# Edge bias of the second row tile moved into the heads' block, token normalisation shared by two engines

## The diff under test

The edges, the mask and the bias of row tile 1 leave the projection block; in the heads' block ScalarE makes its edges after the steps of heads 1 and 2 of row tile 0, VectorE its mask after head 2, and GpSimd its bias as the first thing it does. Of every four token tiles ScalarE now normalises the first two and VectorE the last two, each with a semaphore of its own; VectorE does it between the high and the low part of the k weights, and in the second half ahead of the high part of the q weights. The filler transposes ahead of the first k tile go from eight to four.

```diff
@@ heads_project, gpsimd
-            for g in range(2):
-                bias.make_bias(pool, g)
+            bias.make_bias(pool, 0)
@@ heads_project, scalar
-                for t in range(j * HT, (j + 1) * HT):
+                for t in range(j * HT, j * HT + HT // 2):
                     act.activation(z[:, t, :], x_tok[:, t, :], ACT.Identity, bias=ln_c[:, 2, t:t + 1],
-                                   scale=ln_c[:, 1, t:t + 1]).then_inc(z_done, 1)
+                                   scale=ln_c[:, 1, t:t + 1]).then_inc(z_done_a, 1)
...
-                if tile in (("Q", 1, 0), ("Q", 1, 1)):
+                if tile == ("Q", 1, 0):
                     for part in range(2):
-                        bias.make_edges(act, tile[2], part)
+                        bias.make_edges(act, 0, part)
@@ heads_project, tensor
-                    pe.wait_ge(z_done, 2 * tile[1] + 2)
+                    pe.wait_ge((z_done_a, z_done_d)[tile[1] % 2], HT // 2 * (tile[1] // 2 + 1))
...
                             shift_columns(1)
-                            keep_busy(8)
+                            keep_busy(4)
@@ heads_project, vector
+            def normalise(j):
+
+                dve.wait_ge(rstd_done, j + 1)
+                for t in range(j * HT + HT // 2, (j + 1) * HT):
+                    dve.tensor_scalar(z[:, t, :], x_tok[:, t, :], ln_c[:, 1, t:t + 1], ln_c[:, 2, t:t + 1], ALU.mult, ALU.add)\
+                       .then_inc(z_done_d, 1)
...
             high_weights(1)
+            normalise(0)
             low_weights(1)
             statistics(1)
...
                     dve.wait_ge(gain_made, 1)
+                    normalise(1)
                     high_weights(0)
...
-                if tile in (("Q", 1, 0), ("Q", 1, 1)):
-                    bias.make_mask(dve, tile[2])
+                if tile == ("Q", 1, 0):
+                    bias.make_mask(dve, 0)
@@ heads_attend, gpsimd
+            bias.make_bias(pool, 1)
             pool.wait_ge(w_in, 16 * 2)
@@ heads_attend, scalar
-                if h in (1, 2) and 1 <= g < T - 1:
+                if h in (1, 2) and g < T - 1:
                     bias.make_edges(act, g + 1, h - 1)
@@ heads_attend, vector
-                if h == 2 and 1 <= g < T - 1:
+                if h == 2 and g < T - 1:
                     bias.make_mask(dve, g + 1)
```

More of the change, by code:

```diff
@@ L979, in heads_project @@
         names = ("vec_in bv_in ready vec_turned col_made gain_made wide_made shift_qk shift_v by_dim_made sum_made ordered qk_bias_made v_bias_made "
-                 "w_scaled w_high w_split full high low stat_part stats_done rstd_part rstd_done z_done")
+                 "w_scaled w_high w_split full high low stat_part stats_done rstd_part rstd_done z_done_a z_done_d")
         (vec_in, bv_in, ready, vec_turned, col_made, gain_made, wide_made, shift_qk, shift_v, by_dim_made, sum_made, ordered, qk_bias_made, v_bias_made,
-         w_scaled, w_high, w_split, full, high, low, stat_part, stats_done, rstd_part, rstd_done, z_done) = (sem(n) for n in names.split())
+         w_scaled, w_high, w_split, full, high, low, stat_part, stats_done, rstd_part, rstd_done, z_done_a, z_done_d) = (sem(n) for n in names.split())
         x_loaded = [sem(f"x_loaded{j}") for j in range(XQ)]
```

## What the kernel has to compute

```python
nx = _ln(x, ln1_g, ln1_b)
q = (nx @ wq + bq).reshape(b, s, H, HD).transpose(0, 2, 1, 3)
k = (nx @ wk + bk).reshape(b, s, H, HD).transpose(0, 2, 1, 3)
v = (nx @ wv + bv).reshape(b, s, H, HD).transpose(0, 2, 1, 3)
adjf = adj_matrix.astype(jnp.float32)
bias = jnp.where(adj_matrix > 0, 0.1 * edge_attr_matrix * adjf, -jnp.inf)[:, None]
scores = jnp.einsum('bhqd,bhkd->bhqk', q, k) / np.sqrt(HD) + bias
attn = jax.nn.softmax(scores, axis=-1)
out = jnp.einsum('bhqk,bhkd->bhqd', attn, v)
...
x1 = residual + (out @ wo + bo)
```

## Baseline

| what | value |
|---|---|
| time, median of 3 (range) | 500.86 us (500.42 to 501.47) |
| profiled execution, its own time | 500.16 us |
| its span on the slowest core (all cores) | 498.4 us (491.0 to 498.4) |
| TensorE, VectorE, ScalarE, GpSimd busy, share of the span | 90%, 72%, 55%, 34% |
| granted TensorE clock, mean of the slowest core | 0.964 |

### Its profile

How to read it: one execution, slowest core, us unless ns; L and a number is a source line. 1 busy time by engine, 2 the same in 40 slices (tenths; PEclk the granted TensorE clock), 3 DMA queues, 4 the chain that set the end, 5 groups by cost and what they waited for, 6 DMA issues and landing times. The chain is left out here.

```text
span 498.4 us, 9819 instructions; the slowest of 8 cores (491.0 to 498.4 us)
## 1 busy us (share of the span) xinstructions
PE 449.8 (90%) x3788; PEld 395.5 (79%) x3788; DVE 358.0 (72%) x737; ACT 276.5 (55%) x474; POOL 167.6 (34%) x271
## 2 busy tenths in 40 slices
PE   5994999999999997999899884999999999899994
PEld 5792777888788776798888883889988899888983
DVE  5464989999999974956356876467865778568783
ACT  3333988898889785636064651344444545445550
POOL 3011041110111100320001754326783178813886
PEclk9697899999999998999999996999999999999999
DMA  6289801101119101000076421300000000000001
GB/s 165 79 180 193 176 34 43 45 2 44 45 31 277 44 3 33 0 2 0 1 211 266 128 104 35 94 1 1 0 1 1 2 1 1 0 1 3 21 23 42
DMA packets 17966, 29.08 MB, mean 58 GB/s; under 512 B 3448, under 2 KB 13056, under 8 KB 17920
## 3 DMA queue, kind: packets, MB, share of 16 engines
q1 hardware_dynamic: 17904, 28.46, 20.8%
q10 hardware_dynamic: 16, 0.00, 0.0%
HBM read 21.11 MB, written 1.05 MB: 44 GB/s over the span
## 5 line engine op out<-in xcount | busy, mean ns | idle before, releaser
L1507 DVE CUSTOM_DVE_ANT_0 heads_score<-heads_ps_s,bias_bias 128x1024 f32<-128x1024 f32 x64 | 77.8, 1217 | 13.0 <-PE heads_ps_s L1406 13.0
L1348 ACT ACTIVATE heads_prob<-heads_score,heads_row_min 128x1024 f32<-128x1024 f32 x64 | 73.5, 1149 | 18.2 <-DVE heads_row_min L1507 16.5
L1432 PEld LDWEIGHTS heads_ps_t<-ident,heads_prob 128*128 128x128 f32 x512 | 59.1, 142 | 22.0 <-ACT heads_prob L1348 9.5
L1432 PE MATMUL heads_ps_t<-ident,heads_prob 128*128 128x128 f32 x512 | 69.3, 278 | 6.4 <-ACT heads_probT L1354 2.5
L374 PE MATMUL att_ps_o<-att_v_hi,att_prob_hi 128*128 128x258 f32 x192 | 56.4, 294 | 3.8 <-DVE att_y L552 2.1
L344 ACT ACTIVATE att_prob<-att_ps_t 128x512 f32<-128x512 f32 x48 | 26.1, 596 | 56.0 <-PE att_ps_t L446 55.8
L931 POOL TENSOR_TENSOR bias_bias<-bias_bias,bias_edges 128x1024 f32<-128x1024 f32 x8 | 19.1, 2385 | 105.5 <-DVE bias_bias L917 105.5
L375 PE MATMUL att_ps_o<-att_v_lo,att_prob_hi 128*128 128x258 f32 x192 | 54.3, 283 | 0.0
L275 POOL TENSOR_TENSOR att_prob_lo<-att_prob,att_prob_hi 128x256 fp32r<-128x256 f32 x48 | 34.8, 747 | 57.6 <-ACT att_prob_hi L349 57.6
L376 PE MATMUL att_ps_o<-att_v_hi,att_prob_lo 128*128 128x258 f32 x192 | 54.2, 282 | 0.0
L1406 PE MATMUL heads_ps_s<-k_stack,q_stack 96*128 96x512 f32 x128 | 46.8, 449 | 6.3 <-PEq L954 5.9
(11 more groups left out here) (318 smaller groups left out, 1157.3 us busy)
## 6 DMA issues: line engine op xcount, KB each, us to landing
bias_bias<-adj SPq DMA_DIRECT2D x8, 512.0 KB, 3.3
dir_adj_sb<-adj_turned SPq DMA_DIRECT2D x8, 512.0 KB, 4.8
mask<-adj SPq DMA_DIRECT2D x4, 1024.0 KB, 7.1
k_stack<-mask SPq DMA_DIRECT2D x6, 512.0 KB, 8.3
q_stack<-mask SPq DMA_DIRECT2D x6, 384.0 KB, 7.5
mask<-L_gnn_w SPq DMA_DIRECT2D x2, 1024.0 KB, 9.8
x_a<-x SPq DMA_DIRECT2D x4, 256.0 KB, 5.3
out<-x_a SPq DMA_DIRECT2D x8, 128.0 KB, 1.7
```

The source lines that it names most:

```text
L1348: act.activation(prob[n % 2][:], score[n % 3][:], ACT.Exp, bias=row_min[n % 3][:], scale=-1.0, accum_out=sums[g % 3][:, h:h + 1]).then_inc ...
L1432: mm = pe.transpose(bank("turn", n, k)[:, c * P:(c + 1) * P], prob[n % 2][:, at:at + P], ident[:])
L1507: dve.tensor_tensor_reduce(score[n % 3][:], ps_s[n % 2][:], bias.bias[g % 2][:], 1.0, 3.0e38, ALU.add, ALU.min, row_min[n % 3][:]).then_in ...
```

## Measured

New time over old: 0.9956, so close to no change.

The changed kernel took 497.94 us (median of 20; 497.36 to 501.13), the kernel before 500.43 us beside it (median of 20). The ratio is 0.9956, with a 95% interval of 0.9942 to 0.997, or about 2.2 us. The range given, 495.9 to 499.7 us, holds it.

What follows compares the result with a forecast made beforehand. The barrier between projections and heads, held by the second row tile's bias, was taken as the bound where the change acts. Terms: -3.4 + 0.9 - 0.2 - 0.4 = -3.1 us, so 497.8 us, range 495.9 to 499.7.

Steps and rivals of the forecast that it cites:

- 3.4 us off the barrier: Between projections and heads: the second row tile's bias, ending at 45.04 against 41.64 us, leaves the path, saving 3.4 us.
- 0.9 us back in the heads: First heads: ScalarE's 1.14 us, with VectorE's 0.69 beside it, mostly comes back as the engines have little room; costs 0.9 us.
- 0.2 us from the clock at the start of the heads: First head steps: idling about 2.5 us instead of 5.86 may keep the clock up, giving up to 1 us; 0.2 counted.
- 0.4 us from the front: Front: four of eight filler transposes go, half of 1.95 us; VectorE's later split takes part back, leaving 0.4 us gained.
- The feared delay of the first projection: Front: VectorE falls 2 us behind, the first projection starts later; with other losses about 502 us; chance of slower 0.05.

## Review

### Why the prediction was right

The main cause is that the second row tile's bias no longer holds the barrier between the projections and the heads. In the kernel before, GpSimd ended its subtraction for that bias 3.4 us after VectorE's last split (the low part of the last operand), which was the projections' own last work. With the bias move as the only edit, the stretch from the start of that split to the first scores fell from 5.1 us to 1.67, and the mean core ended 2.70 us earlier (2.03 to 3.37). With the new front as the only edit, the stretch stayed at 5.1 us and the mean core ended 0.49 us later (from 0.26 earlier to 1.25 later): no gain that can be seen. The kernel with both parts has a ratio of 0.9956, about 2.2 us.

- **3.4 us off the barrier.** Exact: the stretch fell from 5.10 to 1.71 us in the mean of the cores.
- **0.9 us back in the heads, since ScalarE and VectorE are full there.** Right in size; the price is paid on VectorE. Between its fifth and its sixth score lie 2.69 us in the mean of the cores (2.58 to 2.85) instead of 1.74, which is 0.94 us: VectorE makes the mask in 0.69, after waiting 0.14 to 0.41 us for ScalarE's second half of the edges. Nothing of it is won back, since from the sixth score to the last scores every core of both kernels took 122.4 to 122.5 us. A kernel that makes the same bias earlier in the projection block, behind the first tile's, had the same short barrier and kept the 1.74 us.
- **0.2 us from the clock at the start of the heads.** The size fits, the reason given does not. The prediction thought that a shorter idle stretch might keep the clock up. It fell all the same, but the low stretch was 6.8 us on every core instead of 10.2 on seven of eight. From the first scores to VectorE's fifth score the heads took 8.35 us instead of 8.56. Single cores before the change differ by more (8.28 to 8.87), and why the low stretch was shorter is not shown.
- **0.4 us from the front.** This term was wrong: VectorE's last split started at 37.67 us in the mean, against 37.64 before. The fillers were read on the slowest core, where they ran at the low clock (1.95 us for eight) and did hold the first matmul of k. On cores at full clock, eight fillers ended 0.9 us before VectorE's split did, and k had to wait for that split in both kernels, so halving the fillers freed nothing there. Before k's second half TensorE waits longer for VectorE (1.72 us instead of 1.11 at full clock). On cores whose clock stayed up until then, the last split started at 35.74 to 36.16 us with the old front (six cores of two kernels) and at 36.34 and 36.46 with the new one (one core of each of two kernels): if anything, the new front is slower. The mean start of k, 13.43 us instead of 13.93, is no gain of the new front either: with the bias move alone, and so with the old front, it was 13.29.
- **Not in the sum: 0.7 us lost behind the heads.** From the last scores to the next layer's last gelu took 57.89 us instead of 57.22. This goes with the clock: in the profiled executions of all five kernels, every core compared took 57.1 us there when the clock was low for 3.4 us of it and 57.8 to 58.1 when it was low for 6.8. The longer stretch came on one of eight cores before and on all eight after the change. It came on six of eight with the bias move alone, on two of four with the new front alone and on two of six with the bias earlier in the projection block. So one execution of each kernel does not show that the change brings it; why the clock falls earlier was not tried and stays open.

So the terms add up to -3.39 + 0.74 + 0.03 + 0.68 = -1.94 us for the mean core up to that point, where the forecast was -3.1: the front's 0.4 us did not come, and the 0.7 us was not foreseen. The profiled executions' mean spans differ by 1.4 us (494.3 and 492.9); the last 0.5 lies in stages that the change does not touch, where single cores of one kernel differ by more (34.3 to 37.1 us in one of them). The feared delay of the first projection behind VectorE's earlier work did not come: at full clock k started at 13.27 and 13.28 us.

### What to carry to other kernels

Look at what each engine does last before a barrier: a short chain over three engines that only a later step needs holds everybody there, though each of its operations is cheap and every busy share looks harmless. Move it to where its engines have gaps; here the gaps ahead of the barrier were better for the stage than a place behind it, where VectorE had no gap and the 0.69 us mask, with the wait for its input, cost 0.94 us. And read a term of the sum on several cores: the slowest core's row may show a filler on the path that no core at full clock has there.

### What the runs showed of the hardware

TensorE's idle stretch at the barrier went from 5.86 to 2.47 us on the slowest cores, and the granted clock still fell from 2.4 to 1.2 GHz on all eight cores, just as the heads began or in the idle stretch ahead of them; it came back 6 to 8 us after their first matmul in both kernels. What a low stretch costs differed by stage: at the start of the heads 6.8 us of it instead of 10.2 went with 0.2 us less, while behind the heads 6.8 us instead of 3.4 went with 0.7 to 1.1 us more. And the stretches differ between the cores of one execution: in the kernel before, up to the start of VectorE's last split, three cores had none and the slowest had 10.2 us.
